# Second attention of a two-layer network: normalized rows, bf16 casts and the negation of the decay rows on ScalarE

### Which function is being tuned?

```python
h = _layernorm(x, axis=-1) * (1 + ca) + sa
x = x + ga * _L1_attn_ref(h, L1_attn_W)

def _L1_attn_ref(x, W):                       # T = 512, nh = 16, hs = 8
    qkvgr = jnp.einsum('btc,oc->bto', x, W)
    q, k, v = (qkvgr[..., :C], qkvgr[..., C:2 * C], qkvgr[..., 2 * C:3 * C])
    log_g = jax.nn.log_sigmoid(qkvgr[..., 3 * C:])
    log_G = jnp.cumsum(log_g, axis=1).transpose(0, 2, 1)
    S = jnp.einsum('bhtd,bhsd->bhts', Q, K)
    Tm = DEG * jnp.log(jnp.abs(S) + EPS) + jnp.log(scale)
    Z = Tm + log_G[..., :, None] - log_G[..., None, :]
    Z = jnp.where(mask, Z, -jnp.inf)          # causal
    P = jnp.exp(Z - rowmax(Z))
    y = jnp.einsum('bhts,bhsd->bhtd', P, V) / P.sum(-1)[..., None]
```

### Which lines change?

Four operations that normalize the rows, four casts to bf16 and one negation go from VectorE to ScalarE. VectorE makes a small operation, the shift, for the normalizing, and keeps the two subtractions between the casts. The slots of the preparation move by one, except the last; the waits for PSUM banks follow.

```diff
-            XT, Z, K0, Q0, VT, END = 2, 3, 4, 8, 12, 15
+            shift = sb(mem, "shift1", [P, NT])
+            XT, Z, K0, Q0, VT, END = 3, 4, 5, 9, 13, 15
-            GLINKS = 7
+            GLINKS = 2
 # VectorE, pre
-                        if slot == XT - 1:
-                            norm_rows(dve, b, s_rstd, s_norm, b + 1)
+                        if slot == 1:
+                            dve.wait_ge(s_rstd, b + 1)
+                            nc.vector.scalar_tensor_tensor(out=shift[:, :], in0=mv[:, :, 0], scalar=-1.0, in1=rstd[:, :],
+                                                           op0=ALU.mult, op1=ALU.mult).then_inc(s_sh, 1)
                         if slot == Z + 5:
-                            if not fresh:
-                                dve.wait_ge(s_dg, (b - 1) * H1)
-                            link(nc.vector.tensor_copy(gp[par][:, :], g[:, :]), 3)
+                            dve.wait_ge(s_gp, 4 * b + 1)
+                            nc.vector.tensor_tensor(gr[:, :], g[:, :], gp[par][:, :], ALU.subtract).then_inc(s_gr, 1)
                         if slot == Z + 7:
-                            link(nc.vector.tensor_tensor(gr[:, :], g[:, :], gp[par][:, :], ALU.subtract), 4)
-                            nc.vector.tensor_copy(gp[par][32:64, :], gr[32:64, :])
-                            link(nc.vector.tensor_copy(gp[par][64:P, :], gr[64:P, :]), 5)
-                        if slot == Z + 9:
-                            link(nc.vector.tensor_tensor(gr[64:P, :], gr[64:P, :], gp[par][64:P, :], ALU.subtract), 6)
-                            link(nc.vector.tensor_copy(gp[par][64:P, :], gr[64:P, :]), 7)
-                            nc.vector.tensor_scalar(gn[par][:, :], gp[par][:, :], -1.0, None, ALU.mult).then_inc(s_g, 1)
+                            dve.wait_ge(s_gp, 4 * b + 3)
+                            nc.vector.tensor_tensor(gr[64:P, :], gr[64:P, :], gp[par][64:P, :], ALU.subtract).then_inc(s_gr, 1)
 # ScalarE, pre
+                        if slot == 2:
+                            act.wait_ge(s_sh, b + 1)
+                            for i in range(NT):
+                                last = act.activation(xn[:, i, :], X[:, bass.ds(b * NT + i, 1), :].rearrange("p o d -> p (o d)"),
+                                                      ACT.Identity, bias=shift[:, i:i + 1], scale=rstd[:, i:i + 1])
+                            last.then_inc(s_norm, 1)
                         if slot == XT:
-                            norm_scalar(act, hT[:, :], s_xt, s_h, b + 1)
+                            norm_scalar(act, hT[:, :], s_xt, s_h, b + 1, MISC[XT % 2])
+                        if slot == Z + 4:
+                            act.wait_ge(s_gch, (b + 1) * GLINKS)
+                            if not fresh:
+                                act.wait_ge(s_dg, (b - 1) * H1)
+                            act.activation(gp[par][:, :], g[:, :], ACT.Copy).then_inc(s_gp, 1)
+                        if slot == Z + 5:
+                            act.wait_ge(s_gr, 2 * b + 1)
+                            act.activation(gp[par][32:64, :], gr[32:64, :], ACT.Copy).then_inc(s_gp, 1)
+                            act.activation(gp[par][64:P, :], gr[64:P, :], ACT.Copy).then_inc(s_gp, 1)
+                        if slot == Z + 7:
+                            act.wait_ge(s_gr, 2 * b + 2)
+                            act.activation(gp[par][64:P, :], gr[64:P, :], ACT.Copy).then_inc(s_gp, 1)
+                            act.wait_ge(s_gp, 4 * b + 4)
+                            act.activation(gn[par][:, :], gp[par][:, :], ACT.Copy, scale=-1.0).then_inc(s_g, 1)
 # TensorE, pre
                         if slot == XT:
-                                pe.wait_ge(s_vc, b)
+                                pe.wait_ge(s_enc, b)
                         if slot == Z:
-                                pe.wait_ge(s_enc, b)
+                                pe.wait_ge(s_q, b * NG1)
                         if slot == END:
-                            pe.wait_ge(s_q, (b + 1) * NG1)
+                            pe.wait_ge(s_vc, b + 1)
```

More of the change, by code:

```diff
@@ L1406, in adaln_two_layers @@
             rec = sb(mem, "rec1", [P, H1, NT])
+            shift = sb(mem, "shift1", [P, NT])
             DECAY, OWN, EARLY = bank[3:6]
             MISC = (bank[7], bank[6])
-            XT, Z, K0, Q0, VT, END = 2, 3, 4, 8, 12, 15
+            XT, Z, K0, Q0, VT, END = 3, 4, 5, 9, 13, 15
             (s_in, s_cst, s_nch, s_gch, s_och, s_fch, s_pch, s_var, s_rstd, s_norm, s_xt, s_h, s_z, s_ab, s_mn, s_ez, s_lz, s_g, s_et, s_eg,
              s_en, s_enc, s_kp, s_kh, s_k, s_qp, s_qh, s_q, s_v, s_vc, s_vd, s_qs, s_st, s_mag, s_p, s_dg, s_de, s_pd, s_pv, s_oc,
-             s_ot, s_u, s_y, s_x) = (sem(f"a1_{n}") for n in (
+             s_ot, s_u, s_y, s_x, s_sh, s_gp, s_gr) = (sem(f"a1_{n}") for n in (
                  "in", "cst", "nch", "gch", "och", "fch", "pch", "var", "rstd", "norm", "xt", "h", "z", "ab", "mn", "ez", "lz", "g", "et",
                  "eg", "en", "enc", "kp", "kh", "k", "qp", "qh", "q", "v", "vc", "vd", "qs", "st", "mag", "p", "dg", "de", "pd", "pv",
-                 "oc", "ot", "u", "y", "x"))
[1 row of a table added]
             QUARTER = HD1 ** -0.25
-            GLINKS = 7
+            GLINKS = 2
             def run(pre, head, tail, late=lambda slot: None):
```

### What does the profiler show before the change?

The page is one execution under the profiler, slowest core; times in us unless marked ns, Lnnn a source line. Parts: engine busy times, 40 slices in busy tenths (PEclk is TensorE's granted clock), DMA queues, the critical chain, the costliest instruction groups (busy, mean ns, idle before and its releaser), DMA issues. The chain is left out here.

```text
span 3527.6 us, 74551 instructions
## 1 busy us (share of the span) xinstructions
PE 2931.7 (83%) x23326; PEld 2287.8 (65%) x23328; DVE 2543.1 (72%) x7077; ACT 2031.2 (58%) x4997; POOL 1296.7 (37%) x1568
## 2 busy tenths in 40 slices
PE   5999999999999955999963887787777778548998
PEld 3777777777777733799952665565565666447777
DVE  4999999999999869433336887787777878643444
ACT  3777777777777730455543766676666666413443
POOL 0000000000000021677754666666666767415430
PEclk9999999999999987999976988898889989858999
DMA  3000000000000030111131000000000000201111
GB/s 91 31 28 30 30 27 30 30 28 30 28 30 30 31 102 13 36 48 47 46 88 46 1 2 3 2 2 2 2 2 2 2 2 2 63 40 39 38 39 30
DMA packets 97823, 103.73 MB, mean 29 GB/s; under 512 B 22800, under 2 KB 73104, under 8 KB 96928
## 3 DMA queue, kind: packets, MB, share of 16 engines
q1 hardware_dynamic: 84720, 74.08, 6.8%
q0 software_dynamic: 12832, 26.31, 2.5%
HBM read 78.32 MB, written 22.02 MB: 28 GB/s over the span
## 5 line engine op out<-in xcount | busy, mean ns | idle before, releaser
L567 ACT ACTIVATE PN<-duo,nmax 128x512 f32<-128x512 f32 (+3 forms) x1024 | 526.1, 526 | 298.5 <-DVE nmax L451 295.4
L1620 DVE TENSOR_SCALAR PT<-duo 128x384 int32<-128x384 int32 (+1 forms) x768 | 413.5, 593 | 217.7 <-PE duo L1810 209.9
L451 DVE CUSTOM_DVE_ANT_0 duo<-duo,maskW 128x512 f32<-128x512 f32 (+3 forms) x1024 | 475.0, 514 | 21.6 <-PE duo L633 21.5
L1697 ACT ACTIVATE PT<-PT 128x384 f32<-128x384 f32 (+1 forms) x768 | 373.6, 554 | 186.9 <-DVE PT L1620 186.0
L244 POOL TENSOR_TENSOR rstd<-mv,half 128x4 f32<-128x4 f32 x32 | 32.4, 1014 | 1071.2 <-DVE mv L228 1071.1
L632 PE MATMUL duo<-KH,QS 128*128 128x256 f32 (+2 forms) x1024 | 386.5, 388 | 6.7 <-DVE QS L440 3.3
L647 PE MATMUL duo<-ident,PN 128*128 128x128 f32 x2560 | 348.8, 275 | 1.3 <-DVE PT L474 1.3
L647 PEld LDWEIGHTS duo<-ident,PN 128*128 128x128 f32 x2560 | 288.8, 141 | 68.3 <-issue 45.9
L474 DVE COPY PT<-duo 128x512 f32<-128x512 f32 x384 | 261.8, 682 | 79.9 <-PE duo L647 78.8
L633 PE MATMUL duo<-KL,QS 128*128 128x256 f32 (+2 forms) x1024 | 316.8, 326 | 0.0
L1518 POOL TENSOR_TENSOR PT<-PT,Dg 128x256 f32<-128x256 f32 x256 | 196.0, 766 | 327.7 <-ACT PT L1697 326.8
(11 more groups left out here) (371 smaller groups left out, 7348.0 us busy)
## 6 DMA issues: line engine op xcount, KB each, us to landing
RS<-recd SPq DMA_DIRECT2D x256, 128.0 KB, 2.8
rows<-hn_h SPq DMA_DIRECT2D x32, 256.0 KB, 2.3
yg<-ffn SPq DMA_DIRECT2D x32, 256.0 KB, 3.5
W<-in_w SPq DMA_DIRECT2D x3, 1792.0 KB, 12.4
X<-in_x SPq DMA_DIRECT2D x16, 256.0 KB, 5.4
Y<-in_w SPq DMA_DIRECT2D x2, 2048.0 KB, 9.8
out<-X SPq DMA_DIRECT2D x16, 256.0 KB, 2.3
hg<-rows,idx POOLq DMA_INDIRECT x136, 2.5
```

Of the source, the lines that this page charges most:

```text
L451: ins = nc.vector.tensor_tensor_reduce(out=tile, in0=tile, in1=maskW[:, (NT - 1 - i) * P:S], scale=-1.0, scalar=-MASKED, op0=ALU.add, op1= ...
L567: ins = act.activation(PN[:, h % 4, pc:pc + (i + 1) * P], bank[(3 * h + k) % SRING][:, c:c + (i + 1) * P], ACT.Exp, bias=nmax[:, h % 2, i: ...
L1620: nc.vector.tensor_scalar(PT[:, h % PRING, c:c + w].bitcast(I32), bank[(3 * h + k) % SRING][:, m:m + w].bitcast(I32), 0x7FFFFFFF, None, AL ...
L1697: act.activation(pt, pt, ACT.Square, bias=POW_EPS * QUARTER, scale=QUARTER).then_inc(s_p, 1)
```

### How long did it take before?

| what | us |
|---|---|
| median of three runs | 3538.35 (3527.62 to 3543.2) |
| time of the profiled execution | 3529.32 |
| its span | 3527.6 |
| second attention, within the span | about 1,890 to 3,030 |
| VectorE, ScalarE, TensorE, GpSimd busy, 2300 to 2400 us | 85.4, 70.5, 79.2, 71.9 of 100 |
| first cast to bf16 (line 1564), median | 0.50 |
| cast of 32 partitions (line 1567), median | 0.84 |
| negation (line 1572), median | 0.70 |

### What was predicted before the run?

The order of work inside each head, no single engine, bounds the second attention; 4 + 5.6 - 3 - 4 - 1, near 1.6 us per batch, up to 3 with clock, over fifteen batches: 25 to 45 us saved, 3508 us (3468 to 3552).

### Did it help?

Slower: a run takes 2.1% more time than it did.

The changed kernel takes 3608.73 us (median of four runs, 3605.57 to 3614.12), the kernel before 3532.98 in the same session: a ratio of 1.0211, 95% interval 1.0189 to 1.0233. It is slower by 2.1%, about 76 us.

The account below looks back on a forecast made before the run.

Parts of the forecast that it names:

- the normalizing leaves the path, about 4 us per batch: Four normalizing operations, 2.9 us per batch on VectorE, leave the path on ScalarE; gain about 4 us with idle around them.
- the casts leave VectorE, 2.8 us for each of two heads: Casts and negation around VectorE's absolute values held the next heads up; moving them saves 5.6 us per batch together.
- two heads with a wait lengthen to 6.4 us, 3 and 4 us lost: ScalarE's waits for subtractions, slots 9 and 11: heads take 6.4 us against 3.4 and 2.4; 3 and 4 us lost.
- the logarithm's table loads move, 1 us: Two table loads move to a head without VectorE's long division to hide them; about 1 us more per batch.
- TensorE's shorter idle keeps its clock up: On TensorE, shorter idle also keeps the clock up, raising the saving from near 1.6 to up to 3 us per batch.
- The way to the other side: ScalarE's two waits also delay squares, GpSimd and TensorE by 2 us more each, ending near 3565 us; slower 0.21.

### Why was the prediction wrong?

The forecast was a gain of 25 to 45 us; the kernel became 76 us slower. The main cause is the place of two waits. ScalarE's second to fourth cast and the negation stand in slots 9 and 11, and so do the VectorE subtractions that they need, but VectorE runs a slot one head later. ScalarE works in order, so it stood 3.5 and 3.3 us in each batch, the exponential of the decay came late, and TensorE, which may not begin the next decay without it, stood 2.8 and 4.5 us. With these casts and the negation one slot later on ScalarE, and nothing else changed, the kernel took 3472.70 us: 136 us less, and 1.7% under the kernel before.

The forecast knew of the two waits and booked 7 us per batch for them; 8.2 were measured. The step that failed is the one beside them, the saving of the casts, which was added up as if the waits left it alone: of 5.6 us per batch 1.5 came. And the sum lacked most of what heads 4 to 8 lost, 5.7 us per batch, of which 1 was booked. The steps one by one:

- Step "the normalizing leaves the path, about 4 us per batch": right where it acts, and undersized. Heads 2 and 3 became 5.8 us shorter per batch. But the gain was booked for the whole, and it is not kept. With the normalizing and the moved slots alone the kernel took 3544.59 us, 0.3% over the kernel before: heads 4 to 10 grew by 6.7 us.
- Step "the casts leave VectorE, 2.8 us for each of two heads": failed. Those heads, 11 and 13, became 0.8 and 0.7 us shorter. VectorE was free, but TensorE, which had just stood still, was not: its granted clock behind the stands was 0.62 and 0.52, and the same score products took 1.52 us instead of 0.89. With the casts one slot later the clock there was 1.00, and the two heads were 2.1 and 1.9 us shorter than before. So 4.0 us were there to be had; the 5.6 were too many from the start, as the casts and the negation of these heads took 2.0 (0.84 and 1.17) and 1.5 us (0.83 and 0.70) on VectorE.
- Step "two heads with a wait lengthen to 6.4 us, 3 and 4 us lost": the mechanism is right, and so is the first of them, head 10, with 6.5 us; the second, head 12, took 7.8. That is 2.8 and 5.4 more than before. The second term lacked the two evictions of head 11 (0.8 us) that stand between ScalarE's casts and its exponential, and the lower clock of the decay and score products behind it.
- Step "the logarithm's table loads move, 1 us": heads 6 and 7 grew by 1.4 us in sum; what part of it is the loads' was not separated.
- Not in the sum: head 5, 2.1 us. There VectorE's addition of two SBUF operands took 3.9 us instead of 0.7, as long as GpSimd worked without a gap. With one operand read from PSUM it took 0.27 us, and the hold went to the next such operation; the kernel gained 15 us. Nor was head 4 (0.8 us, not followed) or head 8 in it: VectorE's scan over the gates moved into it with the slots, and it grew by 1.4 us.
- The clock was counted as a gain ("TensorE's shorter idle keeps its clock up"). In one batch of each kernel it rose in heads 2 and 3, from 0.73 to 1.00 granted, but over 2100 to 2800 us it fell, from 0.89 to 0.85, as the stands of heads 10 and 12 came in; with the casts one slot later, and these stands gone, it was 0.90.
- The way to the other side that the forecast named, 2 us more at each of the two waits and near 3565 us, points the right way, but the two heads lost only 1.2 us more than booked (8.2 against 7). The saving of the casts was 4.1 us short, and heads 4 to 8 lost 4.7 more than booked.

By head the whole is: 5.8 us saved in heads 2 and 3 and 1.2 in head 9 (the casts moved alone saved the same there), 8.2 lost to the two waits, 1.5 saved behind them, 5.7 lost in heads 4 to 8, and 0.6 in the rest: 6.0 us per batch, from 70.0 to 76.0.

The page Perfetto Trace Analysis of the Trainium skill, in its section Optimizing Scalar/DVE Operations, says that moving work to ScalarE may make sense if VectorE is saturated. Here VectorE was busy for 549.9 of the 700 us from 2100 to 2800 in the kernel before, and its busy time was not what decided: it fell by 84 us and the kernel lost 76, while the same work on ScalarE, with two blocks one slot later, gained 1.7%. What bounded the heads was a chain through three engines.

### What carries over to other kernels?

Where each engine runs its own program in order, a wait costs not the time of the operation behind it but everything queued behind that wait: before work goes to another engine, put down for both sides in which step they really run, since the same slot number need not be the same time. If the consumer's turn comes before the producer's, move it later; here that alone was worth 136 us. Book a saving at one place only after asking which engine takes over as the limit in the next steps, and at what clock it does so.

### What did the runs show of the hardware?

An addition of 128x108 elements with both operands in SBUF, 0.27 us at its shortest, took 3.9 us on VectorE while GpSimd ran operations back to back, and ended 0.13 us behind the last of them, in each of fourteen batches. It was thus held not by one GpSimd operation (the longest there took 1.04 us) but through the rest of one and four more in a row. Reading one operand from PSUM freed it, and VectorE's next operation with two SBUF operands was held instead: it took 3.5 us for 0.69. The page SBUF — State Buffer of the Trainium skill, in its section Who interferes with whom, says that such a VectorE instruction contends with a GpSimd instruction that reads SBUF. The trace agrees, and shows that the wait can span a whole row of them.

The casts cost ScalarE the same on 32, 64 or 128 partitions (0.63 us each). On VectorE, in the kernel before, they did not go by the partitions: 0.50 us for 128, 0.84 for 32, and 1.17 and 0.83 for 64. GpSimd was at work beside the last three, and its operations there took up to 1.18 and 1.22 us, against 0.73 and 1.03 elsewhere. Whether the two engines held each other up there was not tested.
